# The scan stage of a fused four-layer kernel: tiles one further ahead, a ring of twelve x tiles, and weight pieces settled with a lag

### Which function is being tuned?

```python
def _L0_attn_ref(tokens, norm_w, W_in, b_in, W_out, b_out, W_skip, b_skip, log_decay):
    ms = jnp.mean(tokens * tokens, axis=-1, keepdims=True)
    x = tokens * jax.lax.rsqrt(ms + EPS) * norm_w
    decay = jax.nn.sigmoid(log_decay)
    u = jnp.einsum('bsd,nd->bsn', x, W_in) + b_in
    def step(state, u_t):
        state = decay * state + u_t
        return (state, state)
    ...
    y = jnp.einsum('bsn,dn->bsd', states, W_out) + b_out
    y = y + jnp.einsum('bsd,ed->bse', x, W_skip) + b_skip
    return tokens + y
# layer 2 (bit_linear, depthwise conv, silu, bit_linear) needs its weights in three values:
def weight_quant(w):
    scale = 1.0 / jnp.clip(jnp.mean(jnp.abs(w)), 1e-05)
    return jnp.clip(jnp.round(w * scale), -1, 1) / scale
```

### What was edited?

The ring of x tiles grows from 10 to 12 and that of weight pieces in the scan stage from 4 to 6; a separate row buffer is dropped, its rows use the `tt` tiles. Norm, turn and stats run one tile further ahead. The projection of a window is issued one loop turn earlier, and `skip` of a window's first tile goes with the others. The fetch of a tile goes out at the beginning of the turn for tile n + 9 (it was n + 6 at the end). Stores are issued by ScalarE one turn after the addition, weight loads by SyncE. `run` is split into `read` (ScalarE) and `settle` (VectorE, and the next load), and `settle` follows `read` by `lag` steps: 2 in the scan stage, 1 elsewhere.

```diff
-    xs = [sb(stk, nc, "a_xs%d" % i, [128, 1024], F32) for i in range(10)]
+    more = [sb(stk, nc, "a_wst%d" % i, [128, 1024], F32) for i in range(2)]
+    xs = [sb(stk, nc, "a_xs%d" % i, [128, 1024], F32) for i in range(12)]
...
     def leave(n):
-        x, y = xs[n % 10], tt[n % 3]
+        x, y = xs[n % 12], tt[n % 3]
         t = p.op("gpsimd", lambda E: E.tensor_tensor(x[:], y[:], x[:], ALU.add), after=[out_y[n]])
         fin_t[n] = t
-        store[n] = p.copy("sync", "a_y%d" % (n % 10), y_t[n], x[:], after=[t])
+
+    def put(n):
+        x, t = xs[n % 12], fin_t[n]
+        store[n] = p.copy("scalar", "a_y%d" % (n % 12), y_t[n], x[:], after=[t])
...
-            for buf in (st_in, st_out) for i in range(2)]
+            for buf in (st_in, st_out) for i in range(2)] + [b[:] for b in more]
+    ring_free = [t_wi, t_wi, t_wt, t_wt] + [None] * 2
...
-    for n in range(NT + 3):
-        if n + 4 < NT:
-            norm(n + 4)
+    for n in range(8, 12):
+        fetch(n)
     stats(4)
+    norm(4)
+    turn(4)
+    stats(5)
+    for n in range(NT + 4):
+        if n + 5 < NT:
+            norm(n + 5)
         if 1 <= n <= NT:
             rescale(n - 1)
+        if 3 <= n < NT + 3:
+            put(n - 3)
+            if n + 9 < NT:
+                fetch(n + 9)
...
         for _ in range(3):
             next(stream, None)
-        if n + 5 < NT:
-            stats(n + 5)
-        if n + 1 < NT and (n + 1) % 4 != 0:
+        if n + 6 < NT:
+            stats(n + 6)
+        if n + 1 < NT:
             skip(n + 1)
         if n < NT:
             outer(n)
-        if n + 4 < NT:
-            turn(n + 4)
+        if n + 5 < NT:
+            turn(n + 5)
         if n < NT:
             join(n)
-        if n + 4 < NT and n % 4 == 3:
+        if n + 2 < NT and n % 4 == 2:
             project(n // 4 + 1)
-            skip(n + 1)
         if 2 <= n < NT + 2:
             leave(n - 2)
-            if n + 6 < NT:
-                fetch(n + 6)
         if n < NT:
             finish(n)
...
-    def run(self, steps, ring, ring_free, rt, scr, out_free, queue="sync"):
+    def run(self, steps, ring, ring_free, rt, scr, out_free, lag):
...
+        def settle(j):
+            kind, w, n = steps[j]
+            st, r = ring[j % R], n % 2
+            emptied[j] = read_t[j]
+            if kind == "round":
+                emptied[j] = t = p.op("vector", lambda E: E.tensor_scalar(
+                    rt[r], st, -ROUND, 1.0, ALU.add, ALU.min),
+                    after=[read_t[j], rt_free[r]] + out_free)
+                rt_free[r] = self.done[w][n] = p.op("vector", lambda E: E.tensor_scalar(
+                    self.dst[w][n], rt[r], -1.0, None, ALU.max, saturate=False),
                     after=[t] + out_free)
             if j + R < len(steps):
                 fetch(j + R)
+
+        for j in range(min(R, len(steps))):
+            fetch(j)
+        for j in range(len(steps) + lag):
+            if j >= lag:
+                settle(j - lag)
+            if j < len(steps):
+                read(j)
             yield
...
-    stream = fw.run([("round", 1, n) for n in range(32)], ring, [None] * 6, rt, None, [],
-                    "scalar")
+    stream = fw.run([("round", 1, n) for n in range(32)], ring, [None] * 6, rt, None, [], 1)
```

More of the change, by code:

```diff
@@ L214, in build_l0_attn @@
     dec_c = sb(stk, nc, "a_decc", [128, 4], F32)
-    brow = sb(stk, nc, "a_brow", [1, 4, 1024], F32)
     b3 = sb(stk, nc, "a_b3", [96, 1024], BF16)
@@ L232, in build_l0_attn @@
     bst = [sb(stk, nc, "a_bst%d" % i, [128, 2, 6], F32) for i in range(4)]
-    pv = [sb(stk, nc, "a_pv%d" % i, [128, 8], F32) for i in range(10)]
+    pv = [sb(stk, nc, "a_pv%d" % i, [128, 8], F32) for i in range(12)]
     po = [sb(stk, nc, "a_po%d" % i, [128, 5], F32) for i in range(3)]
@@ L247, in fetch @@
     def fetch(n):
-        x_ld[n] = p.copy("sync", "a_x%d" % (n % 10), xs[n % 10][:], x_t[n],
-                         after=[store.get(n - 10)])
+        x_ld[n] = p.copy("sync", "a_x%d" % (n % 12), xs[n % 12][:], x_t[n],
+                         after=[store.get(n - 12)])
     fetch(0)
@@ L253, in build_l0_attn @@
     for dst, src in ((normw[:], dram["norm_w"][:]), (b_in[:], dram["b_in"][:]),
-                     (brow[0:1, 0, :], dram["b_out"][:]), (brow[0:1, 1, :], dram["b_skip"][:]),
+                     (tt[0][0:1, :], dram["b_out"][:]), (tt[1][0:1, :], dram["b_skip"][:]),
                      (dec_c[:, 0:2], dram["log_decay"][:])):
@@ L273, in build_l0_attn @@
     t = p.op("gpsimd", lambda E: E.tensor_tensor(
-        brow[0:1, 0, :], brow[0:1, 0, :], brow[0:1, 1, :], ALU.add), after=[t_cin])
+        tt[0][0:1, :], tt[0][0:1, :], tt[1][0:1, :], ALU.add), after=[t_cin])
     for j, row in enumerate((0, 32, 64)):
         t = p.op("gpsimd", lambda E, row=row: E.tensor_copy(
-            b3[row:row + 1, :], brow[0:1, 0, :]), after=[t, t_m])
+            b3[row:row + 1, :], tt[0][0:1, :]), after=[t, t_m])
         if j < 2:
             t = p.op("gpsimd", lambda E, row=row: E.tensor_copy(
-                brow[0:1, 2, :], b3[row:row + 1, :]), after=[t])
+                tt[2][0:1, :], b3[row:row + 1, :]), after=[t])
             t = p.op("gpsimd", lambda E: E.tensor_tensor(
-                brow[0:1, 0, :], brow[0:1, 0, :], brow[0:1, 2, :], ALU.subtract), after=[t])
+                tt[0][0:1, :], tt[0][0:1, :], tt[2][0:1, :], ALU.subtract), after=[t])
     t_b3 = t
@@ L290, in stats @@
     def stats(n):
-        bs, v, x = bst[n % 2], pv[n % 10], xs[n % 10]
+        bs, v, x = bst[n % 2], pv[n % 12], xs[n % 12]
         p.op("vector", lambda E: E.bn_stats(bs[:, 0, :], x[:, 0:512]),
@@ L294, in stats @@
         t = p.op("vector", lambda E: E.bn_stats(bs[:, 1, :], x[:, 512:1024]))
-        t = p.op("vector", lambda E: E.bn_aggr(v[:, 0:2], bs[:]), after=[t, t_t.get(n - 10)])
+        t = p.op("vector", lambda E: E.bn_aggr(v[:, 0:2], bs[:]), after=[t, t_t.get(n - 12)])
         aggr_t[n] = t
@@ L299, in stats @@
             v[:, 2:3], v[:, 1:2], 1.0 + 1e-4, 1e-9, ALU.mult, ALU.add),
-            after=[t, t_t.get(n - 10)], sig=False)
+            after=[t, t_t.get(n - 12)], sig=False)
         t = p.op(g, lambda E: E.tensor_scalar(v[:, 3:4], v[:, 1:2], 1e-5, None, ALU.add))
@@ L307, in norm @@
     def norm(n):
-        v, x, t = pv[n % 10], xs[n % 10], small_t[n]
+        v, x, t = pv[n % 12], xs[n % 12], small_t[n]
         xr_t[n] = p.op("scalar", lambda E: E.activation(
@@ L372, in join @@
         t = out_end[n]
-        v, o, x, y = pv[n % 10], po[n % 3], xs[n % 10], tt[n % 3]
+        v, o, x, y = pv[n % 12], po[n % 3], xs[n % 12], tt[n % 3]
         for half in range(2):
@@ L438, in build_l0_attn @@
         steps += [("round", 0, n)] + ([("sum", 1, n + 6)] if n < 26 else [])
-    stream = fw.run(steps, ring, [t_wi, t_wi, t_wt, t_wt], [b[:] for b in rt],
-                    [b[:] for b in scr], t_wk, "scalar")
+    stream = fw.run(steps, ring, ring_free, [b[:] for b in rt],
+                    [b[:] for b in scr], t_wk, 2)
     project(0)
     skip(0)
+    for n in range(8, 12):
+        fetch(n)
     stats(4)
-    for n in range(NT + 3):
-        if n + 4 < NT:
-            norm(n + 4)
+    norm(4)
[4 more added lines that the diff above has]
+            norm(n + 5)
         if 1 <= n <= NT:
             rescale(n - 1)
+        if 3 <= n < NT + 3:
+            put(n - 3)
+            if n + 9 < NT:
+                fetch(n + 9)
         if n == 12:
@@ L507, in __init__ @@
         self.rs_t, self.done = [None] * nw, [{} for _ in range(nw)]
-    def run(self, steps, ring, ring_free, rt, scr, out_free, queue="sync"):
+    def run(self, steps, ring, ring_free, rt, scr, out_free, lag):
         p, R = self.p, len(ring)
-        load, emptied, rt_free, scr_t = {}, {}, [None, None], [None, None]
+        load, read_t, emptied, rt_free, scr_t = {}, {}, {}, [None, None], [None, None]
         def fetch(j):
             _, w, n = steps[j]
-            load[j] = p.copy(queue, "%s_w%d" % (self.pref, j % R), ring[j % R], self.src[w][n],
+            load[j] = p.copy("sync", "%s_w%d" % (self.pref, j % R), ring[j % R], self.src[w][n],
@@ L516, in fetch, with read @@
                              after=[emptied[j - R] if j >= R else ring_free[j % R]])
[L518 to L521, removed]
+        def read(j):
+            kind, w, n = steps[j]
+            st, sl = ring[j % R], j % 2
             if kind == "sum":
[L523 to L526, removed]
+                read_t[j] = scr_t[sl] = p.op("scalar", lambda E: E.activation(
+                    scr[sl], st, AF.Abs, accum_out=self.acc[w][:, n:n + 1]),
@@ L527, in run @@
                     after=[load[j], scr_t[sl]] + out_free)
-                self.parts[w].append(emptied[j])
+                self.parts[w].append(read_t[j])
             else:
-                t = p.op("scalar", lambda E, st=st, w=w: E.activation(
+                read_t[j] = p.op("scalar", lambda E: E.activation(
```

(18 more changed lines are left out.)

### What does the profiler show before the change?

One profiled execution on the slowest core, in us unless ns is written; L12 is line 12 of the kernel. 1 busy time (PEld: TensorE's weight loads), 2 busy tenths in 40 slices (PEclk: granted clock), 3 DMA queues, 4 the chain that ended last, 5 costly groups with the idle time before them and its releaser, 6 DMA issues.

```text
span 2909.5 us, 34254 instructions; the slowest of 8 cores (2891.4 to 2909.5 us)
## 1 busy us (share of the span) xinstructions
PE 2149.2 (74%) x11460; PEld 1012.8 (35%) x11460; DVE 1916.0 (66%) x3275; ACT 1626.4 (56%) x2462; POOL 1193.5 (41%) x1431
## 2 busy tenths in 40 slices
PE   2565543456989889989889761888889748888886
PEld 1222221122434344444333320345545414333332
DVE  3445554689888878888867772577777645666653
ACT  2554443355646555565558550477777736666664
POOL 4333333302554646465545442222221044555544
PEclk9777766688999999999999885999999769999998
DMA  5765554331101111111035443344443392232111
GB/s 171 219 209 181 181 181 138 133 123 44 59 30 59 37 58 37 58 51 37 29 123 177 160 141 102 64 92 99 101 96 74 87 231 87 73 108 92 69 44 72
DMA packets 155703, 300.29 MB, mean 103 GB/s; under 512 B 77534, under 2 KB 83678, under 8 KB 155532
## 3 DMA queue, kind: packets, MB, share of 16 engines
q1 hardware_dynamic: 128312, 219.44, 24.7%
q10 hardware_dynamic: 21236, 73.42, 8.0%
q0 software_dynamic: 5984, 5.24, 1.3%
HBM read 227.29 MB, written 75.50 MB: 104 GB/s over the span
## 4 chain that ended last, share of the span: by engine, by line
PE 32%; DVE 30%; POOL 13%; ACT 12%; issue 6%; DMA 5%; SPq 1%; ACTq 0%; POOLq 0%
PE c_psH L767 8%; PE b_psP L1189 5%; PE c_psO L879 5%; DVE c_cv L782 3%; DVE c_cv L779 3%; POOL b_xs L1118 2%; PE f_psO L1446 2%; DMA a_xs<-x 2%; DVE c_w L537 2%; POOL a_xs L404 2%; PE b_psP L1210 2%; ACT c_cv L773 2%; PE f_psH L1534 1%; PE f_psQ L1547 1%; DVE c_mxb L811 1%
## 5 line engine op out<-in xcount | busy, mean ns | idle before, releaser
L767 PE MATMUL c_psH<-c_xqT,c_w 128*128 128x512 bf16 x2048 | 529.8, 406 | 130.8 <-DVE c_cv L782 129.7
L767 PEld LDWEIGHTS c_psH<-c_xqT,c_w 128*128 128x128 fp8e4 x2048 | 203.6, 102 | 402.9 <-issue 208.8
L779 DVE SCALAR_TENSOR_TENSOR c_cv<-c_psH,c_cw,c_cv 128x510 f32<-128x510 f32 x256 | 189.1, 739 | 158.1 <-ACT c_cv L773 157.3
L773 ACT ACTIVATE c_cv<-c_psH,c_cw 128x512 f32<-128x512 f32 x256 | 174.4, 681 | 204.1 <-PE c_psH L767 202.8
L879 PE MATMUL c_psO<-c_w,c_h2b 128*128 128x512 fp8e4 x1024 | 251.6, 394 | 24.1 <-DVE c_h2b L869 24.1
L879 PE MATMUL c_psO<-c_w,c_h2a 128*128 128x512 fp8e4 x1024 | 246.5, 385 | 0.0
L1250 ACT ACTIVATE b_pr<-b_psS,b_nb,b_scl 128x128 bf16<-128x128 f32 x512 | 192.5, 465 | 92.6 <-DVE b_nb L1246 91.9
L1189 PE MATMUL b_psP<-b_xqT,c_w 128*128 128x512 bf16 x1024 | 235.6, 384 | 4.8 <-DVE b_qg L1200 3.1
L1539 ACT ACTIVATE f_hs<-f_psH,f_b 128x512 bf16<-128x512 f32 x256 | 168.1, 684 | 116.9 <-PE f_psH L1534 116.8
L1118 POOL TENSOR_SCALAR b_xs<-b_xs,b_mv 128x1024 f32<-128x1024 f32 x32 | 91.0, 2844 | 320.6 <-DVE b_mv L1116 315.8
L862 ACT ACTIVATE c_ur<-c_uf,cmagic 128x512 f16<-128x512 f32 x256 | 180.2, 712 | 41.4 <-POOL c_uf L854 22.5
(11 more groups left out here) (284 smaller groups left out, 4564.9 us busy)
## 6 DMA issues: line engine op xcount, KB each, us to landing
a_stout<-c_w1t ACTq DMA_DIRECT2D x33, 512.0 KB, 4.4
a_xs<-x SPq DMA_DIRECT2D x32, 512.0 KB, 4.7
x<-a_xs SPq DMA_DIRECT2D x32, 512.0 KB, 2.9
c_xs<-x SPq DMA_DIRECT2D x32, 512.0 KB, 3.3
c_xr<-x SPq DMA_DIRECT2D x32, 512.0 KB, 3.4
c_h2b<-c_w2t ACTq DMA_DIRECT2D x32, 512.0 KB, 3.4
x<-c_xr SPq DMA_DIRECT2D x32, 512.0 KB, 2.6
b_xs<-x SPq DMA_DIRECT2D x8, 2048.0 KB, 10.5
```

What stands on the lines that cost most here:

```text
L767: t = p.op("tensor", lambda E, c=c: E.matmul(h[:], w1[:, c, 128 * i:128 * (i + 1)], xqT[b][:, c, :], start=(c == 0), stop=(c == 7)), after ...
L773: conv_t[(k, i)] = p.op("scalar", lambda E: E.activation(a[:], h[:], AF.Identity, scale=cw[:, 1, i:i + 1]), after=[t, t_const, silu_t.get( ...
L779: t = p.op("vector", lambda E: E.scalar_tensor_tensor(a[:, 1:511], h[:, 0:510], cw[:, 0, i:i + 1], a[:, 1:511], ALU.mult, ALU.add), after= ...
```

### How long did it take before?

| what | value |
|---|---|
| time, median of 3 | 2912.54 us (2910.97 to 3065.39) |
| profiled execution, its own time | 2911.17 us |
| its span, slowest of 8 cores | 2909.5 us (cores 2891.4 to 2909.5) |
| TensorE busy | 2149.2 us (74%) |
| VectorE busy | 1916.0 us (66%) |
| ScalarE busy | 1626.4 us (56%) |
| GpSimd busy | 1193.5 us (41%) |
| moved by DMA | 300.29 MB, mean 103 GB/s |

### What was predicted before the run?

The prediction took hand-overs, not a full engine, to hold the scan stage, with 166 us of VectorE waits only partly recoverable above a transfer floor. Saving 87 us there and nothing later gave 2825 us, range 2770 to 2880.

### Did it help?

Run time went down by 3.8%.

The changed kernel takes 2800.91 us (median of 4, 2799.69 to 2807.48) against 2912.18 us (median of 4): ratio 0.9624, 95% interval 0.9605 to 0.9643, so 111 us less. In some executions of these kernels the cores of one die run at a lower granted clock and take longer; medians are over all executions, ratios and traces leave those out, and of the kernel whose scan lag is undone one execution is left.

A forecast was written before the change was run, and what follows sets the result against it.

The forecast's parts named there:

- VectorE's 121 us of waits for the rounding pass would shrink by two thirds: Scan stage: a lag of two lets VectorE settle pieces read a turn earlier, removing some two thirds of 121 us.
- The scan stage's 87 us: Scan stage: a tile falls from 13.4 to 10.6 us, saving 31 x 2.8 = 87 us.
- a floor of 9.4 us for the transfers: Scan stage: unchanged bytes and transfers busy 0.70 of the time put a floor near 9.4 us under a tile.
- the 45 us of waits for x would go "nearly whole": Scan stage: x tiles asked for about three turns before their statistics remove nearly all 45 us of VectorE's waits.
- the early projection takes the scan off the way to the next window: Scan stage: earlier projection takes the scan off the way to the next window's first tile; no separate size given.
- I add nothing: Later stages: the settling lag acts in a few windows only, so no saving was added for it.
- The rival: Scan stage: weight loads behind x loads on SyncE's queue reach ScalarE late, 1.5 us more per tile; slower by over 2%: 0.04.

The follow-up runs named there:

- new weight stream alone: Kernel before with only the new weight stream (ring of six, loads by SyncE, lag 2 in scan, 1 elsewhere), old tile loop: 2819.14 us, ratio 0.9692.
- new loop alone: Kernel before with only the new tile loop (one tile further ahead, x ring of twelve, early projection, stores by ScalarE), old weight stream: 2897.01 us, ratio 0.9963.

### Why was the prediction right, and where its terms were not?

**The main cause is the lag between ScalarE's rounding pass over a weight piece and VectorE's clipping of it.** Before, both stood in the same turn of the loop and closed a ring through three hand-overs (ScalarE to VectorE, VectorE to GpSimd, GpSimd to ScalarE); a turn of it in the trace took 12.3 us, and no engine was busy throughout. With the old load queue and the new tile loop in both, putting in the lag and its two buffers took the profiled execution from 2888.23 to 2795.71 us: 92.5 us, where the whole change is worth 111. The part of the scan stage in which pieces are rounded fell with it from 266.7 to 199.3 us. With the scan lag taken out of the changed kernel alone, VectorE's waits for the rounding pass rose from 32.1 to 100.5 us and the kernel took 2846.94 instead of 2800.91 us. So up to the last join the lag is worth 73 us where ScalarE issues the loads and 47 us where SyncE does: the new queue mends a part of the same ring, as ScalarE then no longer waits for VectorE to empty a buffer before it issues the next load.

- The time, 2825 us forecast, was 2800.91 us, inside the range of 2770 to 2880.
- The step that VectorE's 121 us of waits for the rounding pass would shrink by two thirds held: 120.8 to 32.1 us. What is left is also as forecast: nine waits of 3.2 us, all but 2.9 us of the sum, on one tile of the ring (a_stin), where the third piece settled in a turn is a rounding piece that ScalarE reads in the same turn.
- The scan stage's 87 us (10.6 us per tile) came out right: the last join moved 88.0 us. On the profiled cores a tile took 10.27 us, 97.8 us less between the first join and the last, but the first join came 7.6 us later, which the sum had not counted. The timeline of the changed kernel (core 1: start us, us, engine, line, operation, tiles, and in brackets the idle time before) shows about half of it:

```profile
68.98 0.61 PE L316 MATMUL a_psT<-ident,a_xr 128*128 128x128 bf16 x8 [3.43 <-ACT a_xr L309]
```

  The transposes of the fifth tile, now issued ahead of the loop, hold TensorE for a normalisation before the second skip product and the first output product can start.
- That the 87 us fit so well is partly luck. The 10.6 us were set 1.2 us above a floor of 9.4 us for the transfers, and that floor multiplied a DMA share of one stretch (0.70, from 130 to 180 us) by the tile time of the whole stage (13.4 us). In that stretch four tiles took 49.3 us (joins at 126.37 and 175.62 us), so the share makes it 0.70 x 12.3 = 8.6 us. After the change the transfers were busy 0.71 of the time from 200 to 395 us, so they did not set the pace there either.
- The step that the 45 us of waits for x would go "nearly whole" held for the waits and failed as a saving. With x asked for late again, 53.3 us of them came back, VectorE's waits for the transposes fell by 41 us, and the last join stayed at 394.9 us. That traced execution took 2803.11 us; two others took 2815.65 and 2816.06 us, so the early x may be worth up to 15 us somewhere that no trace shows, but not 45. The new weight stream alone gave its 91 us with 61.2 us of waits for x. Adding up one engine's waits counted a wait that another would take over.
- The step that the early projection takes the scan off the way to the next window brought nothing: with the projection late the kernel took 2801.81 us.
- "I add nothing" for the later stages left out 21.5 us, nearly all of the 24 us by which the forecast was too high. The second layer's first window uses the same stream with a lag of one, and it became that much shorter with the new stream alone (197.6 us from the last join to ScalarE's copy early in the window after it, against 218.9), not with the new loop alone (219.0). The lag makes most of it: with ScalarE issuing the loads as before it is still 201.7 us.
- The rival, loads on the one SyncE queue that come late because they stand behind an x load which waits for a store, did happen. The waits of SyncE's queue in the changed kernel, 70 to 400 us (us in total, times, longest us):

```profile
SPq L133 <- DMA x<-a_xs: 167.2, 19, 13.2
SPq L133 <- DVE a_rt L546: 49.2, 11, 9.2
```

  ScalarE waited 43.2 us for weight pieces (80 to 400 us, all rows of its waits on them summed), against 6.2 us with the loads on its own queue. With them there VectorE clipped its first piece at 191.7 instead of 199.9 us and the last join came at 386.8 instead of 394.8 us, but the whole kernel took the same time within its interval (2800.17 us). The rival's mechanism was there at a price of some 8 us at most, not the 135 us that lie between the forecast and its 2960 us.

What stays open: the new tile loop is worth some 20 us (2819.14 us for the new stream alone against 2800.91). With the old stream it gained them before VectorE clips its first piece, at 191.8 against 212.1 us, where nothing is rounded yet. Neither the early x nor the early projection carries that part: with one of them undone the first clip came at 200.3 us, with both in place at 199.9. Taking norm, transposes and statistics one tile further ahead, and the stores by ScalarE, were not tried by themselves, nor the lag without its two buffers, nor a lag of three, which would settle no piece in the turn that reads it.

### What carries over to other kernels?

Where two engines hand pieces to each other inside one loop turn and both work in order, look for the ring in the chain of waits before adding up waits: cutting the ring at one hand-over, by consuming what the other engine made some steps earlier, took the part of the stage that held the ring from 266.7 to 199.3 us, with the same operations on every engine. A wait that appears on one engine is worth something only if no other wait takes its place; undoing the early x loads brought back 53.3 us of waits and, in the trace, no time in the stage. And follow a changed helper to every place that calls it: 21.5 us came from a window that the sum had left out.

### What the hardware did that was not expected

The queue that issues the loads did not matter once the lag was in: 167.2 us of SyncE's waits for stores to land, with 249 GB/s moving at a DMA share of 0.78, cost at most 8 us. Without the lag the queue did matter: the last join came at 442.2 us with SyncE issuing and at 459.8 us with ScalarE. TensorE's granted clock rose from 0.70 to 0.83 in the stretch from 230 to 280 us, where it was busy for 36.76 instead of 25.96 us, though no TensorE operation was changed. How much of the gain came by way of this clock is not separated; the ring of hand-overs holds no TensorE work. Both levels are seen in the timeline of the changed kernel, core 1, where eight matmuls of the skip product take 3.46 us at the lower level (1.2 GHz; granted clock 0.53 from 230.0 to 233.5 us) and 1.89 us at the upper (2.4 GHz; 1.00 from 252.0 to 254.1 us):

```profile
229.84 0.38 PE L350 MATMUL a_psY<-a_b,a_ones 96*128 96x512 bf16 x1 [2.33 <-DVE a_tt L376]
230.05 3.46 PE L354 MATMUL a_psY<-a_wsk,a_xrT 128*128 128x512 bf16 x8
...
251.88 0.38 PE L350 MATMUL a_psY<-a_b,a_ones 96*128 96x512 bf16 x1 [2.31 <-DVE a_tt L376]
252.10 1.89 PE L354 MATMUL a_psY<-a_wsk,a_xrT 128*128 128x512 bf16 x8
```

Just before each of the two TensorE had waited 2.3 us for VectorE, so the length of the last pause alone does not tell which level comes.
